# Weights split two tiles ahead, first statistics between maxima, and seven shared chunks ahead of the tiles

**Profiler page.** How to read it: one execution, slowest core, us unless ns; L and a number is a source line. 1 busy time by engine, 2 the same in 40 slices (tenths; PEclk the granted TensorE clock), 3 DMA queues, 4 the chain that set the end, 5 groups by cost and what they waited for, 6 DMA issues and landing times.

```text
span 879.9 us, 22112 instructions
## 1 busy us (share of the span) xinstructions
PE 819.0 (93%) x7600; PEld 556.0 (63%) x7600; DVE 716.5 (81%) x1800; ACT 568.2 (65%) x1170; POOL 489.2 (56%) x605
## 2 busy tenths in 40 slices
PE   2789999999999999999999797999999999999996
PEld 1334544455554545545444486998898898889886
DVE  8878999999999999999996477767777777777673
ACT  2157888888888888888888633545545455554442
POOL 5411434426677666777567566054555464564597
PEclk9569999999999999999999999999999999999999
DMA  5665455546556555555541013345555564553396
GB/s 160 161 139 140 114 135 124 126 122 136 138 135 156 132 132 136 127 152 136 142 109 45 27 41 109 127 138 149 177 153 159 154 174 146 162 170 109 114 274 216
DMA packets 108269, 120.95 MB, mean 137 GB/s; under 512 B 12992, under 2 KB 82944, under 8 KB 108160
## 3 DMA queue, kind: packets, MB, share of 16 engines
q1 hardware_dynamic: 98384, 100.39, 44.3%
q0 software_dynamic: 8704, 18.37, 6.1%
q10 hardware_dynamic: 1072, 0.79, 0.3%
HBM read 69.60 MB, written 49.10 MB: 135 GB/s over the span
## 4 chain that ended last, share of the span: by engine, by line
PE 77%; DVE 15%; issue 5%; ACT 2%; POOL 1%; DMA 0%; POOLq 0%; SPq 0%; DVEq 0%; ACTq 0%
PE ps_o L776 14%; PE ps_s L742 13%; PE ps_s L903 11%; PE ps_st L919 6%; PE ps_turn L919 5%; PE ps_o L919 5%; DVE neg_max L1179 4%; DVE prob_place L1366 3%; PE ps_st L765 3%; PE ps_st L903 3%; PE ps_shared L729 2%; PE ps_turn L720 2%; PE ps_turn L716 2%; PE ps_turn L788 2%; PE ps_shared L811 2%
## 5 line engine op out<-in xcount | busy, mean ns | idle before, releaser
L1179 DVE TENSOR_REDUCE neg_max<-ps_s 128x2 f32<-128x512 f32 x512 | 336.6, 678 | 24.2 <-PE ps_s L742 19.9
L979 ACT ACTIVATE prob_place<-ps_st 128x512 f32<-128x512 f32 x512 | 292.7, 602 | 46.4 <-PE ps_st L765 42.2
L679 POOL DMA_INDIRECT pair_rows<-y,mark_row x144 | 138.2, 960 | 140.0 <-DVE mark_row L1386 72.9
L742 PE MATMUL ps_s<-k_place,place 48*128 48x256 bf16 x1024 | 183.6, 283 | 17.1 <-DVE neg_max L1179 8.9
L765 PE MATMUL ps_st<-place,k_place 51*128 51x256 bf16 x1024 | 179.2, 276 | 1.9 <-ACT prob_place L979 1.4
L1049 ACT ACTIVATE k_place<-prob_place 128x512 f32<-128x512 f32 (+1 forms) x152 | 90.5, 603 | 122.7 <-DVE prob_place L1366 115.3
L607 POOL DMA_INDIRECT slot_rows<-row_place,choice_row x128 | 125.3, 979 | 38.5 <-issue 35.5
L776 PE MATMUL ps_o<-prob_place,v_aug 128*32 128x256 f32 x2048 | 145.3, 391 | 0.0
L742 PEld LDWEIGHTS ps_s<-k_place,place 48*128 48x128 bf16 x1024 | 66.4, 95 | 121.1 <-issue 57.3
L1366 DVE TENSOR_SCALAR prob_place<-ps_s 128x512 f32<-128x512 f32 (+1 forms) x168 | 108.5, 652 | 15.9 <-PE ps_s L903 9.6
L903 PE MATMUL ps_s<-xT_parts,fc_parts 128*128 128x512 f32 (+1 forms) x360 | 84.6, 379 | 8.9 <-DVE fc_parts L1354 8.9
(11 more groups left out here) (170 smaller groups left out, 1412.6 us busy)
## 6 DMA issues: line engine op xcount, KB each, us to landing
k_parts<-qk_place SPq DMA_DIRECT2D x93, 128.0 KB
place<-q_parts SPq DMA_DIRECT2D x62, 192.0 KB, 3.7
k_place<-k_parts SPq DMA_DIRECT2D x62, 192.0 KB, 4.5
place<-in_w_fc SPq DMA_DIRECT2D x40, 256.0 KB, 3.2
place<-in_w_proj SPq DMA_DIRECT2D x40, 256.0 KB
place<-slot_rows SPq DMA_DIRECT2D x32, 272.0 KB, 3.3
row_place<-pair_rows SPq DMA_DIRECT2D x32, 256.0 KB, 3.6
q_parts<-qk_place SPq DMA_DIRECT2D x32, 192.0 KB
```

What stands on the lines that cost most here:

```text
L679: pool.indirect_dma_start(out=pair_rows, out_offset=bass.IndirectOffsetOnAxis(mark_row[:, j % V, q:q + 1], 0), in_=y[:, j % V, q, :], in_o ...
L742: done = pe.matmul(ps_s[S_BANK[h]][:, q, :], q_stack[part, b % U, h // 2, q * P:(q + 1) * P], k_stack[part, b % U, h // 2, :], start=True, ...
L979: act.activation(probs[:, other(h) % 8, :, :], ps_st[h % 2][:, :, :], ACT.Exp, scale=SCALE).then_inc(exp_done, 1)
L1179: dve.tensor_reduce(neg_max[:, b % 2, :, h], ps_s[S_BANK[h]][:, :, :], AX.X, ALU.max, negate=True).then_inc(max_done, 1)
```

**Starting point.**

| what | value |
|---|---|
| time, median of 3 | 881.71 us (881.08 to 883.71) |
| profiled execution, its own time | 881.62 us |
| its span | 879.9 us |
| busy: TensorE, VectorE, ScalarE, GpSimd | 819.0, 716.5, 568.2, 489.2 us |
| TensorE busy in 0 to 26 us, 26 to 36 us | 7.9, 8.4 us |
| TensorE busy in 510 to 555 us, 555 to 600 us | 38.3, 43.7 us |
| TensorE busy in 600 to 800 us, 820 to 870 us | 192.4, 48.0 us |
| TensorE waiting for VectorE's low part of the inputs (L1350), 800 to 880 us | 1.9 us in 4 waits |
| from issue to landing, one tile's rows (272 KB) | 3.3 us |

**Computes.**

```python
x = x + attention(layernorm(x), wq, wk, wv, wo, bo)
flat = layernorm(x).reshape(T, D)
probs = softmax(flat @ router_w.T)
topk_p, topk_i = top_k(probs, 2)
combine[t, topk_i] += topk_p / max(topk_p.sum(-1), 1e-9)
out = mlp(flat, shared_fc, shared_proj)
for e in range(E):
    out = out + mlp(flat, w_fc[e], w_proj[e]) * combine[:, e:e + 1]
x = x + out          # mlp(a, f, p) = square(relu(a @ f.T)) @ p.T
```

**Modification.** Weights' high and low parts are made by `high_weights` and `low_weights`, called for the tile two blocks ahead. ScalarE's high part of the next inputs comes between a block's second and third square. Each tile's loads are issued in the order rows, up weights, then the down weights of the tile before. `PRE` is 7, so 9 chunks follow the tiles. The first 18 batches are loaded by ScalarE's queue in groups of 4, 4 and 8; their statistics stand at listed steps. The fill of the key stacks writes packed pairs as float32, half on VectorE, half on GpSimd. The routing constants are made one step earlier.

```diff
-PRE = 8
+PRE = 7
-    X_GROUPS = [(-3, 0, 1), (-3, 1, 2), (-2, 2, 10), (-1, 10, 18), (2, 18, 20), (4, 20, 22),
+    X_GROUPS = [(-3, 0, 1), (-3, 1, 2), (-3, 2, 6), (-3, 6, 10), (-3, 10, 18), (2, 18, 20), (4, 20, 22),
+    RAMP_STATS = {(-3, 8): (0, 1)}
+    RAMP_STATS.update({(-2, h): (h - 1,) for h in range(3, 9)})
+    RAMP_STATS.update({(-2, h): (h - 2,) for h in range(10, 14)})
+    RAMP_STATS.update({(-1, h): (h + 2,) for h in range(10, H)})
+    def weights_behind(b):
+        ahead = {PRE - 1: [0], PRE: [1, 2]}
+        return ahead.get(b, [b + 2 - PRE] if PRE < b < PRE + TILES - 2 else [])
+        PLACES_AT_ONCE = U * HH * S // 4
+        TWO_ONES = struct.unpack("<f", struct.pack("<I", 0x3F803F80))[0]
 # SyncE, the tiles' loads
-            for j in range(V):
-                load_weights(j)
+            load_up(0)
             sp.wait_ge(slots_filled, 16 * (1 + E))
             scattered_all(sp)
             for j in range(V):
+                if j > 0:
+                    load_up(j)
                 load_rows(j)
-            for j in range(V, TILES):
-                load_rows(j)
-                load_weights(j)
+                load_down(j)
+            for j in range(V, TILES + 1):
+                if j < TILES:
+                    load_rows(j)
+                    load_up(j)
+                if j > V:
+                    load_down(j - 1)
 # GpSimd, in step -1
+                if t == -1:
+                    pool.memset(k_place[:, PLACES_AT_ONCE:], TWO_ONES).then_inc(rows_filled[1], 1)
 # ScalarE
+            act.wait_ge(x_loaded[0], 16)
+            for n in range(2, 5):
+                load_group(act, n)
+            def high_weights(j):
+                if j == 0:
+                    act.wait_ge(pv_done, B * G)
+                wait(act, fc_loaded[j % V], 16 * (j // V + 1))
+                wait(act, h_done, FC * (tile_of(j) - V + 1))
+                act.activation(fc_parts[:, j % V, 0, :], fc[:, j % V, :], ACT.Copy).then_inc(fc_hi_ready, 1)
-                if j == 0:
-                    act.wait_ge(pv_done, B * G)
-                wait(act, fc_loaded[j % V], 16 * (j // V + 1))
-                act.activation(fc_parts[:, j % V, 0, :], fc[:, j % V, :], ACT.Copy).then_inc(fc_hi_ready, 1)
             for b in range(4, ALL):
-                square(b)
+                for f in range(2):
+                    square_piece(b, f)
                 if b + 1 < ALL:
                     high(b + 1)
+                for f in range(2, FC):
+                    square_piece(b, f)
+                for j in weights_behind(b):
+                    high_weights(j)
 # VectorE
-                    dve.memset(k_stack[:, :, :, :], 1.0).then_inc(rows_filled, 1)
+                    dve.memset(k_place[:, 0:PLACES_AT_ONCE], TWO_ONES).then_inc(rows_filled[0], 1)
-                if t == 1:
+                if t == 0:
                     route_constants()
+            def low_weights(j):
+                wait(dve, h_done, FC * (tile_of(j) - V + 1))
+                wait(dve, fc_hi_ready, j + 1)
+                dve.tensor_tensor(fc_parts[:, j % V, 1, :], fc[:, j % V, :], fc_parts[:, j % V, 0, :],
+                                  ALU.subtract).then_inc(fc_ready, 1)
-                wait(dve, fc_hi_ready, j + 1)
-                dve.tensor_tensor(fc_parts[:, j % V, 1, :], fc[:, j % V, :], fc_parts[:, j % V, 0, :],
-                                  ALU.subtract).then_inc(fc_ready, 1)
                 mark_steps(routed(b), 0)
                 if b + 1 < ALL:
                     low(b + 1)
+                for j in weights_behind(b):
+                    low_weights(j)
                 mark_steps(routed(b), 1)
                 finish(b - 1)
```

More of the change, by code:

```diff
@@ L3 @@
 from contextlib import ExitStack
+import struct
 F32 = mybir.dt.float32
@@ L290, in build @@
         vpad_ready = sem("vpad_ready")
-        rows_filled = sem("rows_filled")
+        rows_filled = [sem(f"rows_filled{n}") for n in range(2)]
         x_loaded = [sem(f"x_loaded{n}") for n in range(len(X_GROUPS))]
@@ L429, in added_all, with load_group @@
                 wait(eng, added[n], 16 * blocks_added(n, TILES))
+        def load_group(eng, n):
+            _, first, last = X_GROUPS[n]
+            eng.dma_start(x1_all[:, first:last, :, :], x_batches(first, last)).then_inc(x_loaded[n], 16)
         def store_keys(eng, b):
@@ L448, in _ @@
         def _(sp):
[L449 to L453, removed]
+            load_group(sp, 0)
             for w, src in ((wq_sb, wq), (wk_sb, wk)):
                 sp.dma_start(w[:, :], src).then_inc(qk_weights_loaded, 16)
-            load_group(1)
+            load_group(sp, 1)
             sp.dma_start(bo_sb[:, :], bo.rearrange("(a n) -> a n", a=1).broadcast_to([P, D])).then_inc(consts_loaded, 16)
@@ L459, in _ @@
                 sp.dma_start(w[:, :], src).then_inc(consts_loaded, 16)
-            load_group(2)
             def fill_slots(first, count):
@@ L475, in step @@
                     sp.wait_ge(parts_stored[0], STORED)
-                    sp.wait_ge(rows_filled, 1)
+                    sp.wait_ge(rows_filled[0], 1)
                     load_first(sp, q_stack, q_dram)
@@ L480, in step @@
                     wait(sp, scoresT_done, H * (b - U + 1))
+                    if b == 1:
+                        sp.wait_ge(rows_filled[0], 1)
+                    if b == U // 2:
+                        sp.wait_ge(rows_filled[1], 1)
                     for a in range(2):
@@ L485, in step @@
                                          ).then_inc(stacked[b % 2], 16)
-                for n in range(3, len(X_GROUPS)):
+                for n in range(len(X_GROUPS)):
                     if X_GROUPS[n][0] == t + 1:
-                        load_group(n)
+                        load_group(sp, n)
                 b = t - 1
@@ L516, in entry, with load_up @@
                 return sp.value_load(table[0:1, entry_of(j), n:n + 1], min_val=0, max_val=most)
-            def load_weights(j):
+            def load_up(j):
                 e = entry(j, 0, E - 1)
@@ L523, in load_weights, with load_down @@
                              ).then_inc(fc_loaded[j % V], 16)
+            def load_down(j):
+                e = entry(j, 0, E - 1)
                 if j >= V:
@@ L757, in scoresT_free @@
                     if b == 0:
-                        pe.wait_ge(rows_filled, 1)
+                        pe.wait_ge(rows_filled[0], 1)
                     wait(pe, m_stacked[b % 2], 32 * (b // 2 + 1))
@@ L1041, in high, with square_piece @@
                 act.activation(xT_parts[:, b % V, 0, 0:n_rows], ps_xT[:, 0:n_rows], ACT.Copy).then_inc(xT_hi_ready, 1)
+            def square_piece(b, f):
+                n_rows = blocks(b) * P
+                wait(act, relu_done, FC * b + f + 1)
+                if f == 0:
+                    wait(act, y_done, b - V + 1)
+                act.activation(hid[b % V][:, f, 0:n_rows], relu[:, f % 2, 0:n_rows], ACT.Square).then_inc(hid_done, 1)
             def square(b):
-                n_rows = blocks(b) * P
                 for f in range(FC):
[L1046 to L1049, removed]
+                    square_piece(b, f)
             def step(t):
@@ L1060, in step @@
                         store_keys(act, 0)
-                    if t == -1 and h == H - 1:
+                    if t == -1 and h == ACT_AT["qk_hi"] + 1:
                         act.wait_ge(parts_stored[0], STORED)
-                        act.wait_ge(rows_filled, 1)
+                        act.wait_ge(rows_filled[0], 1)
                         load_first(act, k_stack, k_dram)
@@ L1141, in mean_variance_in, with first_stats @@
                 last.then_inc(mv1_ready, 1)
[L1143 to L1147, removed]
+            def first_stats(b):
+                _, first, last = X_GROUPS[x_group(b)]
                 stats_in(b)
@@ L1429, in step @@
                         mean_variance_out(at - 3)
[L1430 to L1434, removed]
+                    for b in RAMP_STATS.get((t, h), ()):
+                        first_stats(b)
+                    for n, (first_step, first, last) in enumerate(X_GROUPS):
+                        if first_step > 0 and h == 10 and first + t - first_step in range(first, last):
+                            first_stats(first + t - first_step)
             for t in range(FIRST, DRAIN):
```

**Predicted.** TensorE was taken to set the pace in the expert phase, busy 192.4 of 200 us. Gains 8.9 + 1.9 + 2.3 + 1.7 less a 2.2 us stall gave 12.6 us off, so 869.1 us, range 864.5 to 875.0.

**Outcome.** New time over old: 0.9876, so faster.

The changed kernel takes 870.67 us (median of 4, 869.48 to 871.80) against 881.90 us before in the same job: ratio 0.9876, 95% interval 0.9852 to 0.9900, or 11.2 us less. The profiled execution after took 871.80 us, with a span of 869.7 us.

What follows compares the result with a forecast made beforehand.

Steps and rivals of the forecast that it cites:

- Bound and mechanism of the tiles: Expert phase, TensorE sets the pace: weights split two tiles ahead remove seven waits after half-size tiles, 8.9 us.
- Closing chunks: Chunks after the tiles: cutting ScalarE's high part between second and third square removes TensorE's waits for low inputs, 1.9 us.
- Ramp: Kernel start: the key stacks' fill shrinks from 6.88 to 1.7-3.4 us, maxima start earlier, 2.3 us less; constants cost nothing.
- First tile and end: Seven chunks in front: 2.2 us new stall for the first tile's rows; nine behind: last addition 1.7 us earlier.
- The way to slower: Separated loads stall TensorE 0.4 us in each of 40 tiles, atop the first stall: about 886 us; slower 0.03.

**Why the time came out close to the prediction, and which steps did not hold.**

The main cause of the 11.2 us: TensorE no longer waits after each half tile, nor in the closing chunks. From the sixth block's result to the 49th, which holds all 40 tiles and three chunks, the kernel took 275.06 us before and 262.82 after. With both the weights split ahead and the cut between ScalarE's squares taken out it took 274.95 us again, and 884.81 us in all against 870.67. That kernel kept the rest of the change (ramp, order of loads, seven and nine chunks) and was no faster than the kernel before: ratio 1.0018, interval 0.9999 to 1.0037.

**Bound and mechanism of the tiles: the place was right, the credit wasn't.** The prediction said that TensorE sets the pace but waits 8.9 us behind half tiles (the tiles of 256 rows), and that taking the weights' two operations out of the chain removes this. Shown otherwise: with the weights split ahead but all four squares before the high part of the inputs, the kernel took 878.95 us and that stretch 270.06 us, and waits of 0.6 us stayed. With the weights split just before use but the cut kept, it took 872.75 us and the stretch 264.96 us. The chain behind the last rectify was, before, the rest of the fourth square 0.40, high weights 0.62, low weights 0.70, low inputs 0.69 us. The cut lets both high parts start before the last rectify ends; the weights ahead alone move only the weights' pair, and the high part of the inputs takes its place behind the squares. Nor was only 0.7 us left after the last rectify, as the prediction had it: the low inputs ended 1.1 us behind it (748.49 to 749.60), 0.28 of that a wait for their high part. The half tile's down product still covered it, to 749.90. The prediction had credited the cut with 1.9 us in the closing chunks alone.

**Its size was too low.** 8.9 us were counted, 12.24 measured in that stretch. Each wait is recorded as 1.27 us, but from the start of a half tile's down product to the start of the next products it was 3.22 us before (756.55 to 759.77) and 1.75 after (747.95 to 749.70): 1.47 us less. A group of five tiles with one half tile took 32.0 us before and 30.5 after. Seven such groups are 10.5 us. The last half tile, whose wait of 1.08 us the prediction had counted among the closing chunks, gives 1.3 us. The other 0.4 us come of the chunk moved from the front (6.78 us a chunk) to the end (6.33): with eight chunks on each side and both edits the stretch took 263.25 us.

**Closing chunks: the mechanism held, the size was too low, and the numbers agree by luck.** The 1.9 us of the prediction are four waits: the 1.08 us behind the last half tile and 0.27, 0.28 and 0.30 us. The 2.0 us measured from the 49th result on leave the first out. In the prediction's terms 1.3 + 2.0 = 3.3 us were gained where 1.9 were counted, again because a recorded wait is shorter than the delay. They are the cut's: from the 49th result to the 55th the kernel took 40.02 us before, 38.00 after, 39.87 with both edits out and 40.10 with the cut alone out. Tiles and chunks together were 10.8 us predicted and 14.25 measured.

**Ramp: failed.** The prediction took 2.3 us off, and nothing for the routing constants, as falling into idle time. By its own rows the gap was 1.9 us: scores from 23.50 plus 0.4 us, the first maximum at 25.81. The fill shrank as said (1.76 us, its lower bound), the scores came hardly earlier, as said (0.4 us later: 23.91 against 23.50), but the first maximum started 1.7 us later, at 27.50. The constants' casts stood just behind GpSimd's fill of its half (24.78 to 26.58 us) and didn't end before it did. With the constants alone back in their old step the first maximum started at 24.43 and 24.52 us in two executions, and the kernel took 868.13 us (ratio 0.9836 against 0.9876, the intervals overlap). By the end of attention the changed kernel was 0.83 us late, where 2.3 us early was forecast. The constants made early cost 1.2 to 1.5 us of that, read between executions whose granted clock fell in the same places (472.41 against 471.21, 470.32 against 468.80). Even without them attention ended only 0.4 us earlier than before (471.21 against 471.58), though its first maximum started 1.3 us earlier; after the first four maxima VectorE waited for TensorE's scores, 0.49 and 0.99 us. The Trainium skill, SBUF — State Buffer, section "Who interferes with whom", says that GpSimd and VectorE share one pair of ports as an exclusive lock, that casts can take it, and a reduction never does. The traces agree on the last two: casts that take 0.16 to 0.28 us without the fill took 1.5 to 1.6 us beside it, maxima 0.61 us. The lock itself they do not show; the maxima also read PSUM and the casts SBUF, and no run parts the two.

**First tile and end: held in size.** The stall for the first tile's rows was said to be 2.2 us; the step there took 2.26 us more, and 6.78 us as before with eight chunks ahead. (That the rows could be asked for at 549.6 follows from no row that the prediction cites; measured, they were asked for 1.54 us behind the first weights, at 552.98 and 551.44.) The end was said to save 1.7 us; it saved 1.58 (5.35 against 6.93). But the comparison that counts was missed: with faster chunks and eight on each side the end takes 9.2 us, because GpSimd falls behind. So beside the other edits the move saves 3.8 us at the end, not 1.7. By the stages it's worth 2.0 us in all, but the times (870.06 us with eight and eight, 870.67 with seven and nine) don't show it.

**The way to slower did not come.** The prediction feared that the separated loads would stall TensorE 0.4 us in each tile (16 us on 869.1 are 885.1, where it wrote 886). After the first tile's rows no wait of TensorE for a tile's rows or weights is in the trace; the up products of the tiles have 0.0 us of idle time before them.

**Why the sum was near: luck.** Forecast -12.6, measured -11.2. In the profiled executions the ramp was 3.1 us worse than forecast, tiles and chunks 3.5 us better, and 2.57 us went to a lower granted clock between attention and the first block, which no other profiled execution had (it took 871.80 us, the slowest of four). The first two misses cancelled. What stays open is when the clock falls. With the same instructions attention ended at 470.32 us in one execution, which kept 2.4 GHz between 64 and 76 us, and at 472.41 to 473.33 us in four that fell to 1.2 GHz for a part of it. The kernel before and the changed one both fell there, so the 0.83 us between them is not that fall.

**What to carry to other kernels.**

When a product waits for split operands, list the chain behind the last release, and ask of each engine's program order what each edit takes out of it alone; the operation that is named in the wait need not be the one to move. Measure what a wait costs from start to start, at places with and without it, as the recorded end of a product lies behind the next one's start. Before moving small casts into an idle gap, look at what GpSimd does in that gap. Before comparing a stage between two executions, compare their granted clock in and before it.

**What the runs showed of the hardware.**

- VectorE's casts from int32 to float32 in SBUF didn't end while a GpSimd fill of 128x2048 float32 ran (1.5 to 1.6 us instead of 0.16 to 0.28), while maxima over PSUM beside the same fill took 0.61 us each.
- Where nothing holds it, a product starts 0.20 us before the recorded end of the one ahead (749.70 against 749.90); a wait recorded as 1.27 us delayed the products by 1.47 us.
- A fill takes its time by elements, not bytes: 8,192 bf16 elements per partition 6.88 us, 2,048 float32 elements 1.76 us, 0.84 and 0.86 ns each. The Trainium skill, VectorE: DVE Perf Modes, section "Zero memsets can be issued as uint32 (trn2)", says one cycle per element whatever the type; the scaling agrees.
- The same idle time of TensorE, 2.25 us before 500 us, was followed by the lower clock in one profiled execution and not in seven others; the stretch took 2.57 us longer. Idle times of 0.79 and 0.66 us between 63 and 69 us stand in all eight and were followed by it in six; among executions with the same attention instructions, attention ended 2.1 to 3.0 us later where the clock fell than where it didn't.
